# A flamingo-style attention layer: the stage before the first attention step rebuilt

**Profiler page.** The page is one execution under the profiler, slowest core; times in us unless marked ns, Lnnn a source line. Parts: engine busy times, 40 slices in busy tenths (PEclk is TensorE's granted clock), DMA queues, the critical chain, the costliest instruction groups (busy, mean ns, idle before and its releaser), DMA issues.

```text
span 250.3 us, 4760 instructions
## 1 busy us (share of the span) xinstructions
PE 191.9 (77%) x1786; PEld 124.1 (50%) x1786; DVE 156.8 (63%) x457; ACT 135.0 (54%) x227; POOL 74.5 (30%) x63
## 2 busy tenths in 40 slices
PE   0185896999799869997998899889977988743403
PEld 0042633565566546565656665655654665421302
DVE  0261286358687683668687968777779877274340
ACT  0045352365057482759585867668586567752411
POOL 8704184809214210530161117014402101213010
PEclk9999555589999985999999999999999999995555
DMA  5924699205503420162144206201610000000000
GB/s 169 279 116 105 176 351 216 63 0 127 162 5 96 130 63 0 38 163 57 53 112 118 79 0 165 66 18 34 173 31 12 3 1 22 3 16 0 0 16 16
DMA packets 17969, 20.35 MB, mean 81 GB/s; under 512 B 8410, under 2 KB 16154, under 8 KB 17690
## 3 DMA queue, kind: packets, MB, share of 16 engines
q1 hardware_dynamic: 17946, 20.05, 29.4%
HBM read 7.84 MB, written 0.82 MB: 35 GB/s over the span
## 4 chain that ended last, share of the span: by engine, by line
PE 50%; ACT 14%; issue 14%; DVE 14%; DMA 5%; POOL 1%; POOLq 0%; SPq 0%; ACTq 0%; DVEq 0%
PE ps_o L875 10%; PE ps_t L856 9%; PE ps_m L806 7%; PE ps_m L826 7%; DVE mx L605 5%; PE ps_s L838 5%; DMA x_sb<-x 4%; PE ps_m L816 3%; PE ps_m L916 3%; ACT L498 3%; ACT pr L482 3%; ACT hg L498 2%; ACT parts L470 2%; ACT hq L507 1%; PE ps_m L924 1%
## 5 line engine op out<-in xcount | busy, mean ns | idle before, releaser
L605 DVE TENSOR_REDUCE mx<-ps_s 100x1 f32<-100x361 f32 x128 | 61.0, 527 | 25.9 <-PE ps_s L838 25.3
L482 ACT ACTIVATE pr<-ps_t 120x400 f32<-120x400 f32 (+1 forms) x96 | 47.3, 502 | 32.3 <-PE ps_t L856 31.7
L875 PE MATMUL ps_o<-pr,va 120*32 120x100 f32 (+1 forms) x768 | 37.2, 266 | 9.1 <-ACT pr L482 9.1
L856 PE MATMUL ps_t<-stk_q,stk_k 98*120 98x100 bf16 (+1 forms) x384 | 39.0, 230 | 0.3 <-DMA stk_q<-nmT 0.3
L856 PEld LDWEIGHTS ps_t<-stk_q,stk_k 98*120 98x120 bf16 (+1 forms) x384 | 31.0, 140 | 12.6 <-issue 5.5
L806 PE MATMUL ps_m<-ctx_sb,w_sb 128*128 128x361 f32 x64 | 27.8, 570 | 11.7 <-DMA w_sb<-wT 11.7
L838 PE MATMUL ps_s<-stk_k,stk_q 96*100 96x361 bf16 x128 | 35.2, 359 | 1.0 <-DVE mx L605 0.8
L875 PEld LDWEIGHTS ps_o<-pr,va 120*32 120x32 f32 (+1 forms) x768 | 15.5, 109 | 26.6 <-issue 20.9
L399 POOL TENSOR_TENSOR xb<-x,b2g 100x256 f32<-100x256 f32 x8 | 5.8, 727 | 73.9 <-DVE mvf L657 73.9
L826 PE MATMUL ps_m<-w_sb,ctx_sb 128*120 128x256 f32 (+1 forms) x96 | 27.0, 422 | 1.0 <-ACT kqf L454 0.7
L378 POOL TENSOR_TENSOR res<-kqf,parts 128x922 f32<-128x922 f32 x8 | 15.6, 1956 | 28.9 <-ACT parts L470 28.9
(11 more groups left out here) (91 smaller groups left out, 279.8 us busy)
## 6 DMA issues: line engine op xcount, KB each, us to landing
stk_k<-parts SPq DMA_DIRECT2D x48, 180.5 KB, 3.0
ctx_sb<-ctxT SPq DMA_DIRECT2D x8, 361.0 KB, 3.1
stk_q<-parts SPq DMA_DIRECT2D x48, 50.0 KB, 2.4
w_sb<-w1T SPq DMA_DIRECT2D x1, 1024.0 KB, 5.0
w_sb<-w2T SPq DMA_DIRECT2D x1, 1024.0 KB, 7.6
row_sb<-rows SPq DMA_DIRECT2D x1, 897.0 KB, 11.4
x_sb<-x SPq DMA_DIRECT2D x1, 800.0 KB
out<-yo SPq DMA_DIRECT2D x8, 100.0 KB
```

The lines of the kernel that those rows point to most:

```text
L482: nc.scalar.activation(pr[0:KEYS[c], u % 3, :], ps_t[0:KEYS[c], u % 2, 0:G * LQ], ACT.Exp, scale=SCALE).then_inc(exp_done, 1)
L605: V.reduce_max(mx[:, s:s + 1], ps_s[0:LQ, s % 3, 0:LK], AX_X).then_inc(s_read, 1)
L856: last = MM(ps_t[0:KEYS[c], u % 2, j * LQ:(j + 1) * LQ], stk_k[:, b % RING, s, KOFF[c]:KOFF[c] + KEYS[c]], stk_q[:, b % RING, s, :], start ...
L875: last = MM(ps_o[32 * j:32 * j + 32, g * LQ:(g + 1) * LQ], va[0:KEYS[c], b % 2, c, g * G + j, :], pr[0:KEYS[c], u % 3, j * LQ:(j + 1) * LQ ...
```

**Timings so far.**

| what | value |
|---|---|
| median of 3 runs | 250.26 us (250.23 to 256.31) |
| the profiled execution | 252.04 us, span 250.3 us |
| TensorE (PE) busy | 191.9 us, 77% |
| VectorE (DVE) busy | 156.8 us, 63% |
| ScalarE (ACT) busy | 135.0 us, 54% |
| GpSimd (POOL) busy | 74.5 us, 30% |
| granted TensorE clock, 0 to 25, 25 to 50, 50 to 56, 56 to 81 us | 0.9, 0.5, 0.8, 0.9 |
| granted TensorE clock, 225 to 250 us | 0.5 |
| mean DMA rate, 0 to 50 us | 185 GB/s |

**Reference program.**

```python
def layer(x, ctx, ...):                       # x 8x100x256, ctx 8x361x256, 16 heads of 16
    q = layernorm(x) @ wq.T + bq              # 8x100x256
    k, v = ctx @ wk.T + bk, ctx @ wv.T + bv   # 8x361x256
    a = softmax(q k^T / 4) v                  # by head
    x = x + tanh(g_xattn) * (a @ wd.T + bd)
    # bitlinear: activations rounded to 8 bits by row, weights to -1, 0, 1 times their mean magnitude
    h = gelu(bitlinear(layernorm(x), w1, b1)) # 100x1024
    return x + tanh(g_ffn) * bitlinear(h, w2, b2)
```

**Change tried.** Loads are issued in another order and in smaller pieces: the first batch of x alone, then the key weights, the first context, the query weights, the second batch of x, the second context, the value weights; the biases, the other six batches of x, the output weights and the feed-forward weights come behind the stacking DMAs of batch 0 or 1. Steps -2 and -1 get instruction lists of their own. Batch 0 is split in pieces (each half of the keys, then the queries) on VectorE and ScalarE instead of whole on ScalarE and GpSimd, and five of its query stacking DMAs are issued by ScalarE's queue. TensorE begins with nine matmuls on ones whose result is not used. The negative maxima of batch 0 are transposed and sent in two halves of eight heads, and the first attention unit waits for the first half alone. The statistics of x are computed for batch 0, for batch 1, and for the rest. The magnitudes of the feed-forward weights are summed in steps 0 and 1 (one weight each), they are scaled at the end of those steps and bounded and rounded in steps 1 and 2, and the x + bias sum is made batch by batch in the steps.

```diff
-            sp.dma_start(w_sb[:, 1], wT[:, 1]).then_inc(s_wqk, 16)
+            sp.dma_start(x_sb[:, 0], x[0]).then_inc(s_x[0], 16)
+            sp.dma_start(w_sb[:, 1], wT[:, 1]).then_inc(s_wk, 16)
             load_ctx(0)
-            sp.dma_start(x_sb[:, :, :], x.rearrange("b q d -> q b d")).then_inc(s_x, 16)
-            sp.dma_start(col_sb[:, :, :], cols).then_inc(s_col, 16)
-            sp.dma_start(w_sb[:, 0], wT[:, 0]).then_inc(s_wqk, 16)
+            sp.dma_start(w_sb[:, 0], wT[:, 0]).then_inc(s_wq, 16)
+            sp.dma_start(x_sb[:, 1], x[1]).then_inc(s_x[1], 16)
             load_ctx(1)
-            sp.dma_start(w_sb[:, 2:4], wT[:, 2:4]).then_inc(s_wvd, 16)
-            sp.dma_start(row_sb[:, :], rows.partition_broadcast(P)).then_inc(s_row, 16)
+            sp.dma_start(w_sb[:, 2], wT[:, 2]).then_inc(s_wv, 16)
...
+            def first_stack():
+
+                def k_rows(part):
+                    for t in rows_of(part, 0):
+                        sp.dma_start(stk_k[t:TR:NT, 0].rearrange("d h k -> d (h k)"), parts[:, part, 0:CH * LK]
+                                     ).then_inc(stacked[0], 16)
+
+                sp.wait_ge(k0_part, 2)
+                k_rows(0)
+                sp.wait_ge(k0_part1, 2)
+                k_rows(1)
+                sp.wait_ge(k0_part2, 2)
+                k_rows(2)
+                sp.wait_ge(p2_done, 1)
+                for t in rows_of(2, 1):
+                    sp.dma_start(stk_q[t:TR:NT, 0].rearrange("d h k -> d (h k)"), parts[:, 2, CH * LK:CH * KQ]
+                                 ).then_inc(stacked[0], 16)
+                sp.dma_start(row_sb[:, 0:R1], rows[0:R1].partition_broadcast(P)).then_inc(s_row, 16)
+                sp.dma_start(x_sb[:, 2:NB], x[2:NB].rearrange("b q d -> q b d")).then_inc(s_x[2], 16)
...
-                if b == -2:
+                if b == -1:
                     sp.dma_start(w1_sb[:, :, :], w1T).then_inc(s_w1, 16)
+                    sp.dma_start(w_sb[:, 3], wT[:, 3]).then_inc(s_wd, 16)
                     sp.dma_start(w2_sb[:, :, :], w2T).then_inc(s_w2, 16)
...
+                    sp.dma_start(row_sb[:, R1:R1 + F], rows[R1:R1 + F].partition_broadcast(P)).then_inc(s_b1, 16)
...
+            def first_maxima(st, half):
+
+                name = "mT" if half else "mT0"
+                ps = given(act, st, name).bitcast(BF16)
+                nc.scalar.activation(nmhT[:, half, :], ps[0:MR * HALF, 0:LQ], ACT.Copy
+                                     ).then_inc(free[st.bank(name)], 1)
+                act.wait_ge(free[st.bank(name)], st.before(name) + 1)
+                act.dma_start(stk_q[TR:TR + MR, 0, half * HALF:(half + 1) * HALF], nmhT[:, half, :]
+                              ).then_inc(max_loaded[0] if half else first_max, 16)
...
+            def first_step(st):
+
+                k_evict(0, st, 0)
+                xT_evict(0, st)
+                first_part1(0)
+                k_evict(0, st, 1)
+                q_evict(0, st)
+                first_part1(1)
+                first_q_rows(0)
+                first_q_rows(1)
+
+            def second_step(st):
+
+                k_evict(1, st, 0)
+                k_evict(1, st, 1)
+                xT_evict(1, st)
+                q_evict(1, st)
+                part0(1, st)
+                part1(1)
+                first_maxima(st, 0)
+                first_maxima(st, 1)
+                act.wait_ge(s_row, 16)
+                nc.scalar.activation(tg[:, :], gates, ACT.Tanh).then_inc(tanh_done, 1)
...
+                    if b == 0 and u == WABS0_AT:
+                        magnitudes(0, w1_sb[:, :, :].rearrange("p c f -> p (c f)"), CH * F)
+                    if b == 1 and u == WABS1_AT:
+                        magnitudes(1, w2_sb[:, :, :].rearrange("p c f -> p (c f)"), FCH * D)
...
+            act.dma_start(col_sb[:, :, :], cols).then_inc(s_col, 16)
+            act.wait_ge(ones_made, 1)
+            nc.scalar.activation(tg[:, :], ones[:, 0:2], ACT.Exp)
...
+            def first_split(st):
+
+                def of(name):
+                    dv.wait_ge(free[st.bank(name)], st.before(name) + 1)
+
+                k = [slice(half * LK, (half + 1) * LK) for half in range(CH)]
+                q = slice(CH * LK, CH * KQ)
+                for half in range(CH):
+                    of(f"K{half}")
+                    V.tensor_copy(parts[:, 0, k[half]], kqf[:, k[half]]).then_inc(k0_part, 1)
+                    dv.wait_ge(k0_part, half + 1)
+                    V.tensor_tensor(res[:, k[half]], kqf[:, k[half]], parts[:, 0, k[half]], ALU.subtract
+                                    ).then_inc(k0_res, 1)
+                    if half == 0:
+                        dv.wait_ge(k0_part1, 1)
+                        V.tensor_tensor(parts[:, 2, k[0]], res[:, k[0]], parts[:, 1, k[0]], ALU.subtract
+                                        ).then_inc(k0_part2, 1)
+                of("Q")
+                V.tensor_copy(parts[:, 0, q], kqf[:, q]).then_inc(p0_done, 1)
+                dv.wait_ge(p0_done, 1)
+                V.tensor_tensor(res[:, q], kqf[:, q], parts[:, 0, q], ALU.subtract).then_inc(r1_done, 1)
+                dv.wait_ge(r1_done, 1)
+                V.tensor_copy(parts[:, 1, q], res[:, q]).then_inc(p1_done, 1)
+                dv.wait_ge(k0_part1, 2)
+                V.tensor_tensor(parts[:, 2, k[1]], res[:, k[1]], parts[:, 1, k[1]], ALU.subtract
+                                ).then_inc(k0_part2, 1)
+                dv.wait_ge(p1_done, 1)
+                V.tensor_tensor(parts[:, 2, q], res[:, q], parts[:, 1, q], ALU.subtract).then_inc(p2_done, 1)
+
+            def first_step(st):
+
+                stats(0, 1)
+                norm(0)
+                first_split(st)
+
+            def second_step(st):
+
+                stats(1, 2)
+                norm(1)
+                values(0, st, "V01")
+                maxes(0, 0, HALF)
+                first_minus_max(0)
+                maxes(0, HALF, NH)
+                first_minus_max(1)
+                values(0, st, "V2")
+                stats(2, NB)
+                dv.wait_ge(tanh_done, 1)
+                V.tensor_scalar(bdg[:, :], bd, tg[:, 0:1], None, ALU.mult).then_inc(bias_gated, 1)
+                V.tensor_scalar(b2g[:, :], b2, tg[:, 1:2], None, ALU.mult).then_inc(bias_gated, 1)
...
+            def bounded(k):
+
+                dv.wait_ge(w_ternary, 2 * k + 1)
+                V.tensor_scalar(wt[:, k], wt[:, k], ROUND + 1.0, ROUND - 1.0, ALU.min, ALU.max
+                                ).then_inc(w_bounded, 1)
...
+                if 1 <= b <= 2:
+                    bounded(b - 1)
                 if st.up or st.down:
                     scales(st.up, st.down, between)
+                if b == 1:
+                    weight_scale(1, st)
...
+                if u == 0 and b == 0:
+                    pe.wait_ge(first_max, 16)
+                elif u == (UNITS // 2 if b == 0 else 0):
                     pe.wait_ge(max_loaded[b % RING], 16 * (b // RING + 1))
...
+            def first_step(st):
+
+                for _ in range(WARM):
+                    MM(ps_t[:, 0, 0:P], ones[:, :], ones[:, :], start=True, stop=True)
+                pe.wait_ge(ident_made, 1)
+                keys(0, st, 0)
+                xT(0, st)
+                keys(0, st, 1)
+                queries(0, st)
+
+            def second_step(st):
+
+                keys(1, st, 0)
+                keys(1, st, 1)
+                xT(1, st)
+                queries(1, st)
+                values(0, st, 0)
+                values(0, st, 1)
+                scores_q(0, 0, HALF + 2)
+                first_mT(st, 0)
+                scores_q(0, HALF + 2, NH)
+                first_mT(st, 1)
+                values(0, st, 2)
...
+                    if b == 1 and u == WS1_AT:
+                        weight_sum(1, st)
+                    if b == 0 and u == WS0_AT:
+                        weight_sum(0, st)
```

More of the change, by code:

```diff
@@ L52 @@
 STACKS = 16 * 2 * NT
+HALF = NH // 2
+R1 = 3 * D + 2
+WARM = 9
 def head_of(s):
@@ L194, in build @@
         stacked = ring("stacked")
+        k0_part = sem("k0_part")
+        k0_res = sem("k0_res")
+        k0_part1 = sem("k0_part1")
+        k0_part2 = sem("k0_part2")
+        first_max = sem("first_max")
         s_full = sem("s_full")
@@ L325, in step @@
                 b = st.n
-                if 2 <= b + 3 < NB:
-                    if b >= 0:
-                        sp.wait_ge(full[STEPS[b + 1].bank("V2")], STEPS[b + 1].before("V2") + 1)
+                if b == -2:
+                    first_stack()
+                    return
+                if b >= 0 and b + 3 < NB:
+                    sp.wait_ge(full[STEPS[b + 1].bank("V2")], STEPS[b + 1].before("V2") + 1)
                     load_ctx(b + 3)
@@ L381, in residue, with ternary, x_bias @@
                     nc.gpsimd.tensor_tensor(parts[:, 2], res[:, :], parts[:, 1], ALU.subtract).then_inc(p2_done, 1)
[L383 to L394, removed]
```

(70 more changed lines are left out.)

131 lines of the change are left out of this document (65 added, 66 removed).

**Predicted.** The prediction took a chain of loads, splits and stacking, with no engine full, to set the first 44.13 us. It summed 250.3 - 11 (earlier first attention unit) + 4 (given back) to 243 us, between 238 and 249.

**Outcome.** The kernel now needs 2.5% more time.

The changed kernel takes 256.19 us (median of 4 executions, 254.54 to 257.18) against 250.25 (249.15 to 256.31): 1.0246 times the time before, 95% interval 1.0172 to 1.032. The prediction of 243 us, with a range from 238 to 249, was wrong. Run more often, the unaltered changed kernel takes 254.38 us (12 executions, 250.36 to 257.45), a ratio of 1.0076 (1.0019 to 1.0134). Both ratios leave out executions far slower than the fastest of the same kernel, and none of the changed kernel's first four counted as one; over all executions the middle is 255.5 us for the changed kernel (18) and 252.0 for the kernel before (67).

What follows compares the result with a forecast made beforehand.

Steps and rivals of the forecast that it cites:

- the forecast sum: Whole kernel: 250.3 us less 11 gained at the first attention unit plus 4 given back, 243 us.
- 250.3 - 11 + 4: Whole kernel: time before, less the earlier first attention unit, plus what steps 0 to 2 give back: 243 us.
- The way to lose that the prediction named: Start through step 0 into step 1: gaps keep TensorE at 0.5 clock, about 17 us more, 260; slower had 0.05.
- The gain at the first attention unit: Before the first attention unit: it comes 11 us sooner, near 33 us instead of 44.13.
- The loads were ready as forecast: Start: 717 KB instead of some 1,670 KB needed before the first keys, ready near 6.5 us, 5 us sooner.
- The split ended at 16.7 us, not 14: Batch 0's split, in pieces over two engines: 7.5 us instead of 14.9, ending near 14 us.
- Given back in steps 0 to 2: Late statistics and biases, magnitude sums, boundings and scaling together cost 4 to 4.5 us of the gain.
- The statistics of the other six batches, made late: VectorE, behind the maxima: about 6 us with the biases, ahead of normalized x for step 0; costs 1.5 us.
- The sum of a weight's magnitudes in step 0: Sums of 1.89 us between exponentials, with boundings of 1.23 us later: 1 to 1.5 us for each weight.
- the 7 us that the forecast had: Whole kernel: the net gain in the sum, 11 us sooner less 4 us given back, from 250.3 to 243 us.

**Why the prediction was wrong.**

The main cause: TensorE's granted clock fell from 1.0 to 0.5 (2.4 to 1.2 GHz) in steps 6 and 7, the attention of the last two batches, long behind the part that was changed. In the first trace of the changed kernel it was at 0.5 from 186.0 to 196.2 us and from 210.0 to past 220 us, and 8.3 us went there and behind (a lead of 4.2 us at the end of step 5 became a loss of 4.1 at the end). Of the 11 us by which this trace (254.4 us) missed the forecast sum, 8.3 are there and 2.9 at the first attention unit. With seven matmuls on ones per step, whose results are not used, in the waits at the turn of steps 5 to 7, and nothing else, the changed kernel took 249.8 us (247.7 to 252.0) and kept its clock (a mean of 0.88 to 0.92); unaltered it takes 250.4 to 257.5 us, 255.5 in the middle of 18 executions.

- **What failed: the sum took all behind step 2 as fixed**, so that an earlier start would be an earlier end: 250.3 - 11 + 4. Steps 3 to 5 are indeed the same (23.2 us each), and step 7 at full clock is too (15.86 us in another trace of the changed kernel against 15.87), but whether the clock stays up in steps 6 and 7 is not given by their instructions: the same 66 instructions in the same 8.12 us were followed by a fall in one kernel and not in the other. All four traces of the unaltered changed kernel have a late fall. The kernel before was traced once, without one; 16 of its 67 executions took over 254 us, most of them at a mean clock of 0.85 to 0.87, and may have had one, but none of these was traced. With a delay of 1 us in its step 3 it had a late fall in its trace, and three of four executions took 257.7 us or more.
- **The way to lose that the prediction named** was the clock, but only at the start, through step 0 and into step 1, with 260 us. The kind was right, the place wrong for the most part (step 0 was at the low clock for some 13 of its 24 us, step 1 not at all), and slower had a chance of 0.05.
- **The gain at the first attention unit: forecast 11 us, measured 8.1.** The loads were ready as forecast (first keys at 6.65 us). The split ended at 16.7 us, not 14: VectorE's normalization of batch 0 took 3.85 us instead of 0.41, because a GpSimd memset of 7.31 us ran until 9.45 us. With that memset cut in two the split ended at 13.8 us and the first unit came at 33.05 us, where the forecast had both; the 2.9 us were still there at the end of that trace (span 251.5 us), which had the same two late falls.
- **Given back in steps 0 to 2: forecast 4 to 4.5 us, measured 5.3 by the end of step 1** (lead 8.1 to 2.8), and 1.4 of it was won back in step 2, where the kernel before was at the low clock for 6.8 us and the changed one for 3.4. That the sum of these steps, 3.9 us, comes near the forecast is luck, for the shares were other than forecast. The statistics of the other six batches, made late (1.5 us forecast), cost nothing in that trace, where TensorE worked on keys at the low clock meanwhile; with all waits filled and the clock up TensorE waited 1.96 us for them. The sum of a weight's magnitudes in step 0 cost 4.2 us, not 1 to 1.5: a pause of 1.25 us on TensorE, and behind it 6.8 us at the low clock. Without the two sums the kernel, with its late waits filled, took 247.69 us instead of 250.86.
- **At one clock the change is a gain.** With the same added matmuls in the waits of steps 5 to 7 the kernel before took 255.54 us and the changed one 250.86, 4.7 us less, against the 7 us that the forecast had.
- **Open:** what decides whether the clock falls in an execution. Why the changed kernel has the late fall so much more often is not known either. With a delay of 2.3 us the changed kernel kept its fall, with one of 1 us the kernel before had one; no rule drawn from the traces held for both kernels.

**What to carry to other kernels.**

An execution whose TensorE is busy but full of pauses of a microsecond can lose its clock far from what was changed, in one execution and not in another; trace more than one execution of the kernel before, and take a time saved at the start as saved only if the clock behind it is the same. Where a steady stage has such pauses, a few matmuls of 0.19 us with unused results in the waits at the turn of a step are cheaper than one fall of the clock: here 0.4 to 0.5 us in each of steps 6 and 7 against 3 us lost in each. Where no fall would come they are a loss: with some more of them the kernel before took 255.5 us instead of 251.8. A long memset on GpSimd beside VectorE work that others wait for is to be cut or put elsewhere.

**What the hardware showed that was not expected.**

TensorE's clock fell though no pause ahead of it was long: in the 8.12 us before the fall at 186.0 us the longest was 1.00 us and the engine was busy 6.32 us. The Trainium skill, "TensorE: Matmul & The Clock Gate", section "A second HAM failure mode: psum-queue depth-cycling", tells of a kernel in which short, frequent pauses between groups of matmuls made the clock go to and fro between its two levels. These traces agree as far as they go: with the pauses at the turn of steps 5 to 7 filled the clock stayed at 1.00 through steps 6 and 7.

A normalization on VectorE didn't end until GpSimd's memset did: that of 100x256 took 3.85 us and ended at 9.61 us, the memset at 9.45; it took 0.41 us for the next batch with GpSimd idle, and 2.40 us, to 36.00, beside a memset of 4.91 us that ended at 35.85. The Trainium skill, "SBUF — State Buffer", section "SBUF: two separate sides", says that the two engines share a pair of ports as an exclusive lock, held for a whole instruction while the other blocks, and that only some kinds of VectorE operation take it. Both traces agree: the normalization waited, while VectorE's statistics of the same 100x256 (0.43 us, and 0.42 with GpSimd idle) and its operations on 100x1 (0.15 to 0.16 us each) went on unhindered in the same 7.31 us.
